# Expert stage in 128-row slots with fixed last parts, padding written by GpSimd

### Which function is being tuned?

```python
x = x + xattn0(ctx, ctx, layernorm(x))
x = x + ffn0(layernorm(x))            # attention with mixed projections
x = x + xattn1(layernorm(x), ctx, mask)
x = x + moe(layernorm(x))
def moe(x):                           # 8192 tokens, h=128, f=256, 8 experts, top 2
    logits = einsum('th,eh->te', x, router_w)
    topk_logits, topk_idx = top_k(logits, 2)
    combine = scatter(softmax(topk_logits), topk_idx)
    hmid = gelu(einsum('th,efh->etf', x, w1) + b1[:, None, :])
    y = einsum('etf,ehf->eth', hmid, w2) + b2[:, None, :]
    return einsum('eth,te->th', y, combine)
```

### What was edited?

A block becomes a slot of 128 rows. 64 slots (the bound on full ones) take pair and row from the table; each loads the weights of both its experts with one transfer from an array that holds the 28 pairs' weights side by side. The other 28 slots are fixed, one per pair, for what is left over of that pair's list after its full slots; all eight experts' weights for these stay in SBUF in the attention's probability tiles, loaded when the attention is done with them. The order of work is six full slots, then one last part followed by two or three full slots, and so on. GpSimd writes the 28 paddings by indirect DMA, 14 before its output scatters and 14 between them. The copy of the turned rows moves from ScalarE to VectorE, outputs run three steps behind the turn rather than two, and there are three hidden buffers, eight row buffers and four result buffers. A scatter per slot replaces two per block.

```diff
-BLK = 256
+BLK = 128
 WIDE = 260
 PARTS = (0, 32, 64, 96)
 
 SLOTS = 2 * UNITS
-ROWS = 5
+ROWS = 8
 SETS = 4
+STORES = 4
+LEAD = 6
...
-    BLOCKS = (B * TOK + PAIRS * (BLK - 1)) // BLK + 1
+    FULLS = B * TOK // BLK
+    PART_CELLS = [e * E1 + f for e in range(E1) for f in range(e)]
+    work = [(True, s) for s in range(LEAD)]
+    for p in range(PAIRS):
+        work.append((False, p))
+        rest_of = FULLS - LEAD
+        work += [(True, LEAD + s) for s in range(rest_of * p // PAIRS, rest_of * (p + 1) // PAIRS)]
+    BLOCKS = len(work)
+    EARLY = PAIRS // 2
+    place_of = {s: i for i, (full, s) in enumerate(work) if full}
...
+        rw = [sb(f"rw{i}", [P, WIDE]) for i in range(ROWS)]
+        we = [sb(f"we{i}", [P, 2, HID + FC * P + FC]) for i in range(SETS)]
+        kept = [t[:].rearrange("p (e h) k -> p e (h k)", e=2) for t in (*pr, *pt)]
+        xt = [sb(f"xt{i}", [P, P]) for i in range(2)]
+        hid = [km[0][:, i].rearrange("p (k f) t -> p k f t", k=2) for i in range(3)]
+        tmp = [km[1][:, 3, i, :] for i in range(2)]
+        res = [sb(f"res{i}", [P, P]) for i in range(STORES)]
+        where = [sb(f"where{i}", [P, 1], U32) for i in range(STORES)]
...
+        h_bank = psS
+        y_bank = (psT[:, 0, :], psT[:, 1, :])
+
+        def expert(full, s, k):
+
+            if full:
+                return we[s % SETS][:, k, :]
+            e = divmod(PART_CELLS[s], E1)[k]
+            return kept[e // 2][:, e % 2, :]
+
+        def first_bias(full, s, k, f):
+
+            if full:
+                return we[s % SETS][:, k, HID + FC * P + f:HID + FC * P + f + 1]
+            e = divmod(PART_CELLS[s], E1)[k]
+            return mo_b1[:, e, f:f + 1]
...
-            def block_at(row):
-                return sorted_rows[bass.ds(row, BLK), :].rearrange("(p t) c -> p t c", t=2)
-
-            sp.dma_start(block_at(DUMMY), empty[:]).then_inc(filled, 16)
-            def load_block(i):
-                row, high, low = (sp.value_load(tab_i[0:1, k, i:i + 1], min_val=0, max_val=most)
-                                  for k, most in enumerate((DUMMY, E1 - 1, E1 - 1)))
+            def slot_at(row):
+                return sorted_rows[bass.ds(row, BLK), :]
+
+            sp.dma_start(slot_at(DUMMY), empty[:]).then_inc(filled, 16)
+
+            def load_slot(i, full, s):
+                if full:
+                    row = sp.value_load(tab_i[0:1, 0, s:s + 1], min_val=0, max_val=DUMMY)
+                    pair = sp.value_load(tab_i[0:1, 1, s:s + 1], min_val=0, max_val=PAIRS - 1)
+                else:
+                    cell = PART_CELLS[s]
+                    row = sp.value_load(part_at[0:1, cell:cell + 1], min_val=0, max_val=DUMMY - BLK)
+                    sp.wait_ge(pad_d[s // EARLY], 16 * EARLY)
                 if i >= ROWS:
                     sp.wait_ge(by_s, i - ROWS + 1)
-                sp.dma_start(rw[i % ROWS][:], block_at(row)).then_inc(row_in[i % ROWS], 16)
-                if i >= SETS:
-                    sp.wait_ge(by_p, 2 * (i - SETS + 1))
-                for k, e in enumerate((high, low)):
-                    sp.dma_start(we[i % SETS][k][:], d["experts"][bass.ds(e, 1), :, :]
-                                 .rearrange("o p c -> p (o c)")).then_inc(we_in[i % SETS], 16)
-
+                sp.dma_start(rw[i % ROWS][:], slot_at(row)).then_inc(row_in[i % ROWS], 16)
+                if full:
+                    if s >= SETS:
+                        sp.wait_ge(by_p, place_of[s - SETS] + 1)
+                    sp.dma_start(we[s % SETS][:].rearrange("p k c -> p (k c)"), d["pairw"][bass.ds(pair, 1), :, :]
+                                 .rearrange("o p c -> p (o c)")).then_inc(we_in[s % SETS], 16)
+
+            sp.wait_ge(pv_p, 2 * UNITS * NG)
+            for j, tile in enumerate(kept):
+                sp.dma_start(tile, d["experts"][2 * j:2 * j + 2, :, 0:HID + FC * P]
+                             .rearrange("e p c -> p e c")).then_inc(kept_in, 16)
+            sp.wait_ge(filled, 16)
             sp.wait_ge(sc_d, 16 * GROUP * NG)
             sp.wait_ge(fin_s, 14)
-            for i in range(SETS):
-                load_block(i)
-            for e in range(E1):
-                for f in range(e):
-                    row = sp.value_load(fill_at[0:1, e * E1 + f:e * E1 + f + 1], min_val=0, max_val=DUMMY - BLK)
-                    sp.dma_start(block_at(row), empty[:]).then_inc(filled, 16)
-            sp.wait_ge(filled, 16 * (PAIRS + 1))
-            for i in range(SETS, BLOCKS):
-                load_block(i)
+            for i, (full, s) in enumerate(work):
+                load_slot(i, full, s)
...
+            def pad(p):
+                cell = PART_CELLS[p]
+                nc.gpsimd.indirect_dma_start(
+                    sorted_rows[:, :], bass.IndirectOffsetOnAxis(ap=fill_to[:, cell:cell + 1], axis=0),
+                    empty[:, :], None, bounds_check=DUMMY - 1, oob_is_err=False).then_inc(pad_d[p // EARLY], 16)
+
+            gp.wait_ge(fin_s, 2)
+            for p in range(EARLY):
+                pad(p)
             for i in range(BLOCKS):
+                if EARLY + i < PAIRS:
+                    pad(EARLY + i)
                 gp.wait_ge(by_s, i + 1)
                 gp.wait_ge(at_out, i + 1)
-                for t in range(2):
-                    nc.gpsimd.indirect_dma_start(
-                        d["out"].rearrange("b t c -> (b t) c"),
-                        bass.IndirectOffsetOnAxis(ap=where[i % 3][:, t:t + 1], axis=0),
-                        res[i % 3][:, t, :], None, bounds_check=OUT_ROWS - 1,
-                        oob_is_err=False).then_inc(out_d[i % 3], 16)
-            for n in range(3):
-                gp.wait_ge(out_d[n], 32 * len(range(n, BLOCKS, 3)))
+                nc.gpsimd.indirect_dma_start(
+                    d["out"].rearrange("b t c -> (b t) c"),
+                    bass.IndirectOffsetOnAxis(ap=where[i % STORES][:, 0:1], axis=0),
+                    res[i % STORES][:, :], None, bounds_check=OUT_ROWS - 1,
+                    oob_is_err=False).then_inc(out_d[i % STORES], 16)
+            for n in range(STORES):
+                gp.wait_ge(out_d[n], 16 * len(range(n, BLOCKS, STORES)))
...
-            def turned(i):
-                act.wait_ge(bx_p, i + 1)
-                act.wait_ge(bh_p, 2 * (i - 1)) if i >= 2 else None
-                nc.scalar.activation(xt[i % 2][:], x_bank[i % 2][:, 0:2 * P], ACT.Copy).then_inc(bx_s, 1)
-
-            def gelu(i):
-                act.wait_ge(by_p, 2 * (i - 1)) if i >= 2 else None
-                act.wait_ge(we_in[i % SETS], 32 * (i // SETS + 1))
+            def gelu(i, full, s):
+                if i >= 3:
+                    act.wait_ge(by_p, i - 2)
+                if full:
+                    act.wait_ge(we_in[s % SETS], 16 * (s // SETS + 1))
+                act.wait_ge(bh_p, i + 1)
                 for k in range(2):
-                    act.wait_ge(bh_p, 2 * i + k + 1)
                     for f in range(FC):
-                        nc.scalar.activation(hid[i % 2][k][:, f, :], h_bank[k][:, f * 2 * P:(f + 1) * 2 * P], ACT.Gelu,
-                                             bias=we[i % SETS][k][:, HID + FC * P + f:HID + FC * P + f + 1]
-                                             ).then_inc(bh_s, 1)
-
-            for i in range(BLOCKS + 1):
-                if i < BLOCKS:
-                    turned(i)
-                if i >= 1:
-                    gelu(i - 1)
+                        nc.scalar.activation(hid[i % 3][:, k, f, :], h_bank[i % 3][:, (FC * k + f) * P:(FC * k + f + 1) * P],
+                                             ACT.Gelu, bias=first_bias(full, s, k, f)).then_inc(bh_s, 1)
+
+            for i, (full, s) in enumerate(work):
+                gelu(i, full, s)
...
+            def turned(i):
+                dve.wait_ge(bx_p, i + 1)
+                if i >= 2:
+                    dve.wait_ge(bh_p, i - 1)
+                nc.vector.tensor_copy(xt[i % 2][:], x_bank[i % 2][:, 0:P]).then_inc(bx_s, 1)
+
+            def combine(i):
+                src, out = rw[i % ROWS], res[i % STORES]
+                y = y_bank[i % 2]
+                if i >= STORES:
+                    dve.wait_ge(out_d[i % STORES], 16 * (i // STORES))
+                nc.vector.tensor_copy(where[i % STORES][:], src[:, 2 * P + 2:2 * P + 3]).then_inc(at_out, 1)
+                dve.wait_ge(by_p, i + 1)
+                nc.vector.scalar_tensor_tensor(out=tmp[i % 2], in0=y[:, 0:P], scalar=src[:, 2 * P:2 * P + 1],
+                                               in1=src[:, P:2 * P], op0=ALU.mult, op1=ALU.add).then_inc(by_t, 1)
                 dve.wait_ge(by_t, i + 1)
-                for t in range(2):
-                    last = nc.vector.scalar_tensor_tensor(out=out[:, t, :], in0=y[:, 1, t, :],
-                                                          scalar=src[:, t, 2 * P + 1:2 * P + 2], in1=tmp[i % 2][:, t, :],
-                                                          op0=ALU.mult, op1=ALU.add)
```

(188 more changed lines are left out.)

### Where does the old version spend its time?

One profiled execution on the slowest core, in us unless ns is written; L12 is line 12 of the kernel. 1 busy time (PEld: TensorE's weight loads), 2 busy tenths in 40 slices (PEclk: granted clock), 3 DMA queues, 4 the chain that ended last, 5 costly groups with the idle time before them and its releaser, 6 DMA issues.

```text
span 1646.2 us, 35463 instructions
## 1 busy us (share of the span) xinstructions
PE 1428.6 (87%) x11711; PEld 975.1 (59%) x11711; DVE 1160.5 (70%) x3461; ACT 1096.5 (67%) x2960; POOL 692.9 (42%) x1218
## 2 busy tenths in 40 slices
PE   3486999999999999999999999999999763499998
PEld 2354565656565565656565655656565443499997
DVE  1464879898898989898988989898977552133333
ACT  1253787878787878878787778788787341255554
POOL 2113333445354544454553535444452432155555
PEclk9995999999999999999999999999999676699999
DMA  3000000000000000000000000000000005687774
GB/s 81 13 8 12 14 14 8 21 14 27 8 27 14 26 8 26 13 21 20 14 27 8 27 14 26 8 21 2 21 24 5 14 14 188 204 249 232 227 232 129
DMA packets 65811, 84.69 MB, mean 51 GB/s; under 512 B 18250, under 2 KB 35334, under 8 KB 65632
## 3 DMA queue, kind: packets, MB, share of 16 engines
q1 hardware_dynamic: 58720, 69.69, 14.2%
q0 software_dynamic: 6912, 12.75, 2.2%
HBM read 61.95 MB, written 24.10 MB: 52 GB/s over the span
## 4 chain that ended last, share of the span: by engine, by line
PE 46%; DVE 26%; ACT 13%; issue 9%; SPq 3%; POOL 2%; DMA 1%; DVEq 0%; POOLq 0%; ACTq 0%
PE psS L1223 18%; PE psA L1223 11%; DVE nm L1069 8%; PE psT L1455 7%; DVE wc L1154 4%; ACT pt L753 4%; PE psO L1223 3%; PE psX L1223 3%; ACT pr L766 2%; DVE sd L1074 2%; ACT pa L843 1%; ACT pr L762 1%; PE psX L1489 1%; DVE bst L928 1%; PE psX L1251 1%
## 5 line engine op out<-in xcount | busy, mean ns | idle before, releaser
L753 ACT ACTIVATE pt<-psT 128x1024 f32<-128x1024 f32 (+1 forms) x256 | 263.9, 1031 | 193.2 <-PE psT L1455 192.5
L1069 DVE TENSOR_REDUCE nm<-psS 128x4 f32<-128x512 f32 (+1 forms) x512 | 341.8, 668 | 71.9 <-PE psS L1223 70.8
L1223 PE MATMUL psS<-km,qg 32*128 32x512 f32 (+1 forms) x1024 | 295.0, 652 | 6.3 <-DVE sd L1074 4.6
L766 ACT ACTIVATE pr<-psS,nm 128x128 f32<-128x128 f32 (+1 forms) x1024 | 291.3, 382 | 0.0
L1455 PE MATMUL psT<-ident,pr 128*128 128x128 f32 (+1 forms) x2048 | 274.7, 279 | 0.0
L1455 PEld LDWEIGHTS psT<-ident,pr 128*128 128x128 f32 (+1 forms) x2048 | 238.1, 142 | 10.5 <-issue 7.5
L555 POOL TENSOR_TENSOR minus<-zerot,mv 128x1 f32<-128x1 f32 x128 | 34.7, 271 | 438.3 <-DVE mv L931 438.3
L695 POOL DMA_INDIRECT out_x<-res,where x120 | 116.5, 971 | 162.3 <-DVE res L1215 117.4
L762 ACT ACTIVATE pr<-sd 128x512 f32<-128x512 f32 (+1 forms) x256 | 159.7, 624 | 36.3 <-DVE sd L1074 34.9
L1074 DVE TENSOR_TENSOR sd<-psS,nm 128x512 f32<-128x512 f32 (+1 forms) x256 | 172.7, 675 | 8.8
L1223 PE MATMUL psO<-pt,vz 128*32 128x128 f32 (+1 forms) x4096 | 167.8, 282 | 0.2 <-ACT pt L753 0.2
(11 more groups left out here) (229 smaller groups left out, 2624.8 us busy)
## 6 DMA issues: line engine op xcount, KB each, us to landing
we<-in_experts SPq DMA_DIRECT2D x120, 257.0 KB, 3.3
rw<-sorted_rows SPq DMA_DIRECT2D x60, 260.0 KB, 2.9
sorted_rows<-empty SPq DMA_DIRECT2D x29, 260.0 KB, 2.4
X<-in_x SPq DMA_DIRECT2D x16, 256.0 KB, 2.8
ctx_in<-in_ctx SPq DMA_DIRECT2D x16, 240.0 KB, 3.1
msk_in<-in_mask SPq DMA_DIRECT2D x16, 240.0 KB, 2.7
out_x<-res,where POOLq DMA_INDIRECT x120
sorted_rows<-RW,dest POOLq DMA_INDIRECT x64, 2.6
```

The lines of the kernel that those rows point to most:

```text
L753: nc.scalar.activation(pt[n % 2][0:nk], psT[0:nk].rearrange("p a (h t) -> p (a h) t", t=P), ACT.Copy).then_inc(pt_s, 1)
L766: last = nc.scalar.activation(pr[n % 2][:, 4 + r, 0:nk], score_bank(w, n, 1)[:, r * P0[w]:r * P0[w] + nk], ACT.Exp, bias=nm[w][:, n // 2, ...
L1069: nc.vector.tensor_reduce(m, src, AX_X, ALU.max, negate=True).then_inc(nm_s, 1)
L1223: return nc.tensor.matmul(out, lhsT, rhs, start=start, stop=stop, **kw)
```

### How fast was the old version?

| what | value |
|---|---|
| time, median of 3 | 1648.75 us (1646.56 to 1651.9) |
| profiled execution, its time and span | 1648.25 us, 1646.2 us |
| granted TensorE clock, 1360 to 1400 us | 0.63 (TensorE busy 15.73 of 40 us) |
| granted TensorE clock, 1400 to 1450 us | 0.75 (TensorE busy 29.72 of 50 us) |
| granted TensorE clock, 1550 to 1600 us | 1.00 (TensorE busy 50.00 of 50 us) |
| busy in 1550 to 1600 us: VectorE, ScalarE, GpSimd | 17.07, 26.40, 26.42 us |
| DMA share and rate, 1550 to 1600 us | 0.77, 230 GB/s |
| weight load, row load, padding write: KB each | 257.0, 260.0, 260.0 |
| weight load, row load, padding write: us from issue to landing | 3.3, 2.9, 2.4 |

### Did it help?

Change in run time: -3.3%.

The new kernel takes 1592.37 us in the median of four runs (1590.91 to 1595.88), the old one 1647.65 us in four runs beside it; the ratio is 0.9666, with a 95% interval of 0.9638 to 0.9695. The profiled execution took 1592.33 us with a span of 1590.5 us.

A forecast was written before the change was run, and what follows sets the result against it. TensorE at 1.87 us a slot was taken to pace the experts, with SyncE's issue, transfers and GpSimd's scatters close. Start 1374 + 203 for 92 slots + tail 8 = 1585, plus 2.5 to the median: 1587 us, range 1560 to 1616.

The forecast's parts named there:

- a start at 1374 us: Expert stage: first term of the sum, its start, taken as 1374 us; TensorE turned block 0 at 1373.42 us before.
- 203 us for 92 slots: Expert stage: 92 slots of 128 rows at 2.2 us each, taken above three limits within 10 us of each other.
- a tail of 8 us: End of the kernel: 8 us added after the 203 us of slots, giving 1585 us.
- 2.5 us from span to median: Whole kernel: the median time stands 2.5 us over the span, taking 1585 to 1587 us.
- The two ends of the range: Whole kernel: 1.9 us a slot gives 1562 us, 2.5 us a slot gives 1616; stated range 1560 to 1616.
- The slow outcome: Expert stage: weight waits idle TensorE, granted clock stays near half, 343 us of slots, about 1728 us; slower had chance 0.04.
- Half a block's time for half the rows: TensorE in the expert stage: a slot takes 1.87 us against 3.73 a block, 172 us against 224.
- SyncE's issue: Expert-stage loads: 2.18 us per full slot and 1.09 per last part, 170 us before SyncE's own waits.
- the rate of the transfers: Expert-stage DMA: about 54 MB of weights, rows, output and padding, 180 us at a full DMA share.
- GpSimd with two scatters in each of the first fourteen slots: Early expert stage: 0.97 us per scatter, two per slot, above 1.87 us a slot with its gaps.
- about 47 us between the two starts: Old kernel's expert stage, 1373.42 to 1420.28 us: a long gap goes; 15 us of it were four blocks' work.
- a few us: Start of the expert stage: a granted clock of 0.63 adds a few us.

### Why was the prediction right?

**The main cause.** From the moment the table of slots is ready to the end, the kernel went from 278.3 to 222.8 us. Of these 55.5 us, 28.3 come from the padding: with the 28 padding writes put back on SyncE, between the first six slots' loads and the rest, and all else as in the new kernel, the stage takes 251.1 us, because SyncE issues nothing else for 30.74 us and slot 6 reaches TensorE 28.1 us later. By whole times it is much the same: that kernel took 1621.17 us, 28.7 less than the old one beside it, with an interval of 17 to 36. The Trainium skill (Trainium Kernel Development and Optimization, Key Constraints) says that transfers issued from several engines share the same 16 DMA engines, so that spreading them only saves the issuing engine's time. The trace bears out the second half: 81.14 MB moved with the padding on SyncE and 81.13 MB with it on GpSimd, and what was saved is SyncE's issue time; the sharing itself no run here shows.

The other 27.2 us, from 278.3 to 251.1, are what the rest of the change gives together, above all the 92 slots of 128 rows in place of 60 blocks of 256. Behind the padding, TensorE turns its last 56 blocks at 3.80 us each, 209.1 us from the first of them to the last, and in the new kernel with the padding on SyncE its last 86 slots at 2.11 us each, 179.0 us; these 30.1 us are more than the whole, and a longer end takes 4.7 back. The kept weights, the single weight transfer, the copy on VectorE and the added buffers came with the slots and were not tried one by one.

The split is about half and half, and not sharper than that. With the padding taken off alone, in the old kernel (written ahead of the blocks by SyncE and ScalarE), the stage was only 20.6 us shorter and the kernel took 1628.26 us; writing ahead also put off the first block by 13 us.

**The sum held, in part by luck.** It was a start at 1374 us, 203 us for 92 slots and a tail of 8 us, with 2.5 us from span to median: 1587 us, where 1592.37 was measured, within the range of 1560 to 1616. Measured are a first turn at 1373.0 us, 204.1 us from there to TensorE's last matmul at 1577.1 us, a tail of 13.4 us, and 1.8 us from the span to that execution's time. So the 5 us that it fell short are the tail. The 203 us, 2.2 us a slot, were taken and not worked out, from limits that lay close together. The 204.1 us are 21.0 for the first six slots, 177.1 for the next 85 steps and 5.9 from the last turn on, and the limit that cost most was not among those named (below); that the two numbers agree within 1 us is luck. The two ends of the range were added up slightly off: by the same sum 1.9 us a slot gives 1559 us and 2.5 us gives 1614.5, where the prediction has 1562 and 1616. The slow outcome that it allowed for, a granted clock that stays near half, did not come: the clock was 0.77 from 1380 to 1400 us and 1.00 from there until TensorE's work ends.

**The work of TensorE.** Half a block's time for half the rows was right: 1.90 us for an undisturbed slot against 1.87 forecast. The stage did not get all of that. The new kernel's slots from the seventh on come every 2.09 us, which over 85 steps is 16 us more than 1.90 would be.

**The reason for the 2.2 us a slot was only partly right.** The prediction named three limits beside TensorE: SyncE's issue, the rate of the transfers, and GpSimd with two scatters in each of the first fourteen slots.
- SyncE was sized right (2.18 us forecast for a full slot, 2.16 measured) and does cost: with one of its two table reads per full slot left out, the stage was 5.2 us shorter in the one execution profiled, and a slot took 2.04 us. The Trainium skill (DMA: Bandwidth & Descriptors, Latency and other measured facts) puts the floor of such a read at about 600 ns; the trace nearly agrees, with two row loads 0.56 us closer together without it.
- The rate of the transfers was not a limit by itself. With half of the weight bytes a slot took 1.99 us at a DMA share of 0.68; with all the bytes and two more weight buffers it took 1.98 us at 0.90.
- GpSimd was hardly a limit. With its second fourteen paddings moved to ScalarE, slots 6 to 20 took 30.7 us in place of 32.1, and with no padding on GpSimd at all 31.1; the stage as a whole was 3.8 us longer with ScalarE, not shorter.
- What the prediction didn't name cost most of those that were tried: four weight buffers. SyncE issues its loads in order, so while it waits for a free weight buffer, the rows of the slots behind it aren't requested either. With six buffers, and nothing else changed, the stage was 10.5 us shorter, a slot took 1.98 us and the kernel 1581.1 us.

**The size of the gap.** The prediction set about 47 us between the two starts of the old kernel, with 15 of them filled by four blocks, so 32 lost. Taking the padding off gained 28.3 us in the new shape. The first six slots there still take 21.0 us, at a granted clock of 0.50 to 0.77, where six undisturbed ones would take 11.4; the prediction's "a few us" for the clock in the start are part of these 9.6, with the waits for the first rows.

**The tail was mis-sized by 5.4 us.** From the last matmul to the end takes 13.4 us, in place of 7.6 in the old kernel. After its last scatter and the waits behind it, GpSimd's closing drain lasts 8.72 us in the trace, against 0.88 in the old kernel. The drain has 8.72 us in four of the experiments on the new kernel and 7.58 in the one without padding on GpSimd, so the padding accounts for little of it. GpSimd issues 184 indirect transfers in either kernel, so their number isn't the reason, and the DMA share from 1580 to 1590 us is 0.00, so no transfer is under way in it. Why it became longer wasn't tried.

### What carries over to other kernels?

Where one engine issues all loads in order, look at what its wait for one buffer holds back behind it, not only at its rate: here two more buffers of one kind gained 10.5 us with the same bytes to move. When work gets smaller pieces, each piece's issue cost and the number of buffers (counted in pieces, not in bytes) set how far ahead the loads run; recount both. Four weight buffers stood for 4 x 3.73 = 14.9 us of TensorE's work with blocks and for 4 x 1.90 = 7.6 us with full slots, besides the last parts between them. And when a change has several parts, put one back alone: here the padding turned out to be about half of the gain, and the rest of the change the other half.

### What did the runs show that was not expected?

- GpSimd's closing drain lasts 8.72 us against 0.88, with every other engine finished. The 7.8 us between them are lost from the gain, and the cause stays open.
- The table of slots is ready anywhere from 1359.1 to 1370.3 us in the profiled executions, most of them with the same program up to there. A comparison of whole times within 10 us can be misled by it, and the stage's own length leaves it out. How well that length repeats no run shows, since each kernel was profiled once.
- A padding write took SyncE 1.44 us with ScalarE writing the other half beside it, against 1.09 us in the old kernel, where SyncE wrote alone (28 in 30.58 us). That the two queues slow each other is the likely reason, but no run shows it apart.
